# Reordering four engines' work inside one step of a local attention stage

### What does this kernel compute?

```python
x = x + L0_attn(layernorm(x), ...)
x = x + L0_xattn(layernorm(x), ctx_1024, Wq, Wkv, Wc, 64)   # the stage of the change
x = x + L0_ffn(layernorm(x), ...)                           # the recurrence ("steps")
x = x + L1_attn(layernorm(x), ...)
x = x + L1_xattn(layernorm(x), itok, ctx_1024)
x = x + L1_ffn(layernorm(x), ...)

# L0_xattn, w = 64: each chunk of 64 queries sees three chunks of keys
qp = (q @ Wq) / sqrt(8);  k, v = split(kv @ Wkv)
attn = einsum('bcxhd,bzyode->bcxhey', cq, extend(k))
probs = softmax(attn, axis=-1)
out = einsum('bcwhpd,bzdoep->bcwhe', probs, extend(v)).reshape(b, L, dm) @ Wc

# L0_ffn, per row: f, i = sigmoid(...), g = tanh(...)
c = f * c + i * g
```

### What does the change do?

In TensorE's body, the last first scores (`score` of part 3) are issued ahead of `output`, and `turn_again` and `turn_queries` trade places. VectorE does the last `largest` and `place_max`, and then `residual_y`, ahead of the layer norm's statistics, the keys' rest and the cell. ScalarE copies the attention's output (`save_attnT`) ahead of the gates, and `save_again` ahead of `save_queries`. GpSimd's body is unchanged. No instruction is added or taken away.

```diff
@@ VectorE: body(b, four, left)
                     if left >= 1:
                         largest(b + 1, 1 - par, 2)
+                    if left >= 1:
+                        largest(b + 1, 1 - par, 3)
+                        place_max(b + 1, 1 - par)
+                    if inside or b > 0:
+                        residual_y(dve, B, b - 1)
                     if left >= 3:
                         ln_stats(dve, B, b + 3, b + 3)
                     if left >= 2:
                         key_rest_of(b + 2, par)
-                    if inside or b > 0:
-                        residual_y(dve, B, b - 1)
                     if inside or b > 2:
                         cell(b - 3)
-                    if left >= 1:
-                        largest(b + 1, 1 - par, 3)
-                        place_max(b + 1, 1 - par)
                     if left >= 2:
                         key_stack(b + 2, (four + 2) % 4)
@@ ScalarE: body(b, four, left)
                     if left >= 2:
                         save_kv(b + 2, par)
                         save_q(b + 2, par)
+                    if later:
+                        save_attnT(act, B, b - 1)
                     if not isinstance(b, int) or b > 2:
                         squash_gates(b - 3, C.step_bank)
-                    if later:
-                        save_attnT(act, B, b - 1)
                     if left >= 2:
                         save_v(b + 2, (four + 2) % 4)
                     exps_turned(b, 2)
@@
                     exps_sum(b, 1)
+                    if left >= 1:
+                        save_again(b + 1, 1 - par)
                     if left >= 2:
                         save_queries(b + 2, par)
-                    if left >= 1:
-                        save_again(b + 1, 1 - par)
@@ TensorE: body(b, four, left)
                     if left >= 2:
                         turn_v(b + 2, par)
+                    if left >= 1:
+                        score(b + 1, 1 - par, next_four, 3)
                     if later:
                         output(pe, B, b - 1, w_cx[:, :])
-                    if left >= 1:
-                        score(b + 1, 1 - par, next_four, 3)
                     if step or b > 1:
                         turn_step(b - 2, C.step_bank)
                     score_turned(b, par, four, 2)
                     score_turned(b, par, four, 3)
+                    if left >= 1:
+                        turn_again(b + 1, 1 - par, b + 3 if left >= 2 else NB)
+                    score_sums(b, par, four, 1)
+                    weigh(b, four, 2)
                     if left >= 2:
                         turn_queries(b + 2, par)
-                    score_sums(b, par, four, 1)
-                    weigh(b, four, 2)
-                    if left >= 1:
-                        turn_again(b + 1, 1 - par, b + 3 if left >= 2 else NB)
                     weigh(b, four, 3)
                     if left >= 2:
                         score(b + 2, par, after_four, 0)
```

### What does the profiler show before the change?

The page is one execution under the profiler, slowest core; times in us unless marked ns, Lnnn a source line. Parts: engine busy times, 40 slices in busy tenths (PEclk is TensorE's granted clock), DMA queues, the critical chain, the costliest instruction groups (busy, mean ns, idle before and its releaser), DMA issues. The chain is left out here.

```text
span 1272.7 us, 39888 instructions
## 1 busy us (share of the span) xinstructions
PE 1045.8 (82%) x11881; PEld 694.7 (55%) x11897; DVE 921.6 (72%) x3418; ACT 821.3 (65%) x1705; POOL 594.3 (47%) x954
## 2 busy tenths in 40 slices
PE   3788888865788888888866688988987659999998
PEld 1455555543455555555543466666665436666665
DVE  3699999945777777777742488888888657777764
ACT  2699999953677777777752588888886323333331
POOL 6799999912333333333321477777777600000000
PEclk9899999995999999999998799999998879999999
DMA  8200000002100000000002488888886340000000
GB/s 206 56 11 9 10 8 8 2 13 60 33 8 5 6 6 6 6 6 6 7 7 59 145 247 244 253 244 245 245 248 196 111 132 10 9 9 8 8 10 17
DMA packets 109869, 93.03 MB, mean 73 GB/s; under 512 B 9377, under 2 KB 107938, under 8 KB 109522
## 3 DMA queue, kind: packets, MB, share of 16 engines
q1 hardware_dynamic: 108722, 91.43, 24.8%
q10 hardware_dynamic: 1056, 0.48, 0.1%
HBM read 53.87 MB, written 38.01 MB: 72 GB/s over the span
## 5 line engine op out<-in xcount | busy, mean ns | idle before, releaser
L601 PE MATMUL psum<-identb,stacks 128*128 128x128 bf16 x1800 | 138.1, 224 | 63.2 <-DVE stacks L1266 25.9
L905 POOL TENSOR_TENSOR rr<-ms_eps,minus_half 128x32 f32<-128x32 f32 x31 | 168.5, 5436 | 12.9 <-DVE ms_eps L1120 12.3
L601 PEld LDWEIGHTS psum<-identb,stacks 128*128 128x128 bf16 x1800 | 111.5, 100 | 96.3 <-issue 53.6
L1256 DVE TENSOR_REDUCE rowmax<-psum 128x4 f32<-128x768 f32 x128 | 122.6, 958 | 33.5 <-PE psum L2243 33.5
L1449 DVE CUSTOM_DVE_ANT_0 summed<-psum,pos_score 128x128 f32<-128x128 f32 x512 | 117.9, 285 | 35.2 <-DMA pos_score<-skew 13.3
L2033 ACT ACTIVATE pos_rows<-psum 128x512 f32<-128x512 f32 x72 | 43.0, 597 | 137.1 <-PE psum L2623 131.8
L2481 PE MATMUL psum<-consts,summed 128*128 128x128 f32 x512 | 85.0, 291 | 39.0 <-DVE summed L1455 38.9
L1921 ACT ACTIVATE probsT<-psum 128x512 f32<-128x512 f32 x128 | 76.8, 600 | 56.3 <-PE psum L696 30.1
L1455 DVE TENSOR_TENSOR summed<-summed,topmost 128x512 f32<-128x512 f32 x128 | 94.6, 739 | 3.8
L2481 PEld LDWEIGHTS psum<-consts,summed 128*128 128x128 f32 x512 | 59.5, 146 | 63.7 <-DVE summed L1455 50.4
L2647 PEld LDWEIGHTS psum<-w_down,pos_rows 128*128 128x128 f32 x576 | 74.2, 191 | 35.9 <-issue 25.0
(11 more groups left out here) (339 smaller groups left out, 2791.9 us busy)
## 6 DMA issues: line engine op xcount, KB each, us to landing
skew<-pos_rows SPq DMA_DIRECT2D x128, 258.0 KB, 3.4
pos_score<-skew SPq DMA_DIRECT2D x128, 256.0 KB, 3.8
ctxT<-in_ctx_dram SPq DMA_DIRECT2D x1, 2048.0 KB, 8.1
yT<-in_ctx_dram SPq DMA_DIRECT2D x32, 64.0 KB, 1.9
ctxT<-in_ctx_dram SPq DMA_DIRECT2D x32, 64.0 KB, 1.9
out_dram<-X SPq DMA_DIRECT2D x8, 256.0 KB, 2.3
hidden<-in_x_dram SPq DMA_DIRECT2D x27, 64.0 KB, 1.8
pos_rows<-in_ctx_dram SPq DMA_DIRECT2D x25, 64.0 KB, 1.9
```

Of the source, the lines that this page charges most:

```text
L601: last = pe.transpose(turned[:, t, :], stacks[:, which, 2 * t:2 * t + 2, :].rearrange("s h k -> s (h k)"), identb[:, :])
L905: pool.tensor_tensor(out=rr[:, par, :], in0=ms_eps[:, :], in1=minus_half[:, :], op=ALU.pow).then_inc(A.rr, 1)
L1256: dve.tensor_reduce(rowmax[:, par, PT * r:PT * r + PT].rearrange("s (h b) -> s b h", b=2), B.max_space, AX.X, ALU.max, negate=True).then_i ...
```

### What were the times without the change?

| what | value |
|---|---|
| median of 3 runs | 1282.46 us (1274.07 to 1284.29) |
| the profiled execution: time, span | 1274.47 us, 1272.7 us |
| whole span: PE, DVE, ACT, POOL busy | 82%, 72%, 65%, 47% |
| local attention, 400 to 700 us: PE, DVE, ACT, POOL busy | 241.58, 193.01, 198.28, 98.75 us of 300 |
| granted TensorE clock in 400 to 700 us | 0.98 |

### What was predicted before the run?

The prediction took a body as bound by TensorE's order and three waits, which the change only moves; some 30 bodies, each 0.2 us later, add 6 us to 1282.5 us, giving 1288 us, range 1271 to 1298 us.

### Faster or slower?

Change in run time: +1.2%.

The changed kernel takes 1292.95 us (median of 4 runs, 1291.68 to 1297.24) against 1279.32 us for the kernel before in the same comparison (1274.07 to 1284.29). The ratio is 1.0115, with a 95% interval from 1.0082 to 1.0148: it is slower by about 1.2%, 13.6 us. The forecast was 1288 us, with 1271 to 1298 us around it, 6 us more than the time before.

What follows compares the result with a forecast made beforehand.

Steps and rivals of the forecast that it cites:

- ScalarE is free for its two stack copies no earlier than before, although the maxima come early: ScalarE in each body: its free moment stays at 495.36, as the maxima's stack turns at about 493.9, where the queries turned.
- The queries, copied second, hold the first scores back by 0.2 us a body: ScalarE to TensorE: queries ready at about 497.40 instead of 496.38, next first scores at about 497.45 instead of 497.23.
- The 0.93 us saved ahead turns into a wait of about 1 us behind: TensorE: the 0.93 us wait for placed maxima before the second transposition becomes about 1 us waiting for the queries.
- the three waits ahead of it: TensorE's waits per body: 0.34 us for the attention's output, 0.42 us for the residual, 0.93 us for the placed maxima.
- The sum, 30 bodies at 0.2 us each: Whole kernel: some 30 bodies, each 0.2 us later, add 6 us to 1282.5 us.
- The body might shorten by 0.5 us if ScalarE reached its copies earlier: Strongest opposite case: shorter waits before ScalarE's exponentials bring its copies about 0.7 us earlier; kernel ends near 1267 us.
- Chances: Odds for the kernel's time: faster by over 1% 0.16, within 1% 0.64, slower by over 1% 0.20.

### Why the prediction came out with the right sign and under half the size

The main cause: ScalarE copies the maxima's stack ahead of the queries, and the next row's first scores, which head the next turn of the loop, need the queries. With the two copies alone put back in the old order the kernel took 1273.16 us, against 1292.95 us for the change and 1277.56 us before; TensorE's wait for the queries fell from 22.2 to 13.1 us in 200 us. A second cause, as large in the trace, is VectorE's new order in the first four bodies: the 13.8 us that the stage lost are 7.0 us in these four and 7.1 us in the 25 bodies behind them, less 0.3 us at its end.

- **ScalarE is free for its two stack copies no earlier than before, although the maxima come early.** Right. From the first scores to ScalarE's first stack copy a body took 9.15 us before and takes 9.13 us after.
- **The queries, copied second, hold the first scores back by 0.2 us a body.** Right in kind, a little small. From the start of the first copy to the next first scores it was 1.87 us and is 2.18 us, so 0.3 us. After the change the second copy starts 0.91 us behind the first, runs 1.03 us, and another 0.24 us pass until the scores start; the estimate had counted two copies of 1.02 us and 0.05 us. Over the 25 bodies behind the first four the trace shows 7.1 us, 0.28 us each.
- **The 0.93 us saved ahead turns into a wait of about 1 us behind.** Right: 1.23 us for the queries in each body, while the three waits ahead of it went from 31.7 us to 8.7 us in 200 us. A wait was moved, and grew a little.
- **The sum, 30 bodies at 0.2 us each.** This step failed, and with it the size: it took the first four bodies for four more of the loop, worth 0.8 us, and they lose 7.0 us. In them TensorE stood still for the maxima (1.35 us in body 0) and for the queries (1.04 us), and its granted clock fell to 0.50 right after, where the kernel before ran at 1.00. With the old order in the first four bodies alone the kernel took 1280.78 us. Most of it is VectorE's order: a run with VectorE's new order and the two stacks turned and copied as before takes 50.8 us for these bodies, and a run that differs from it there only by VectorE's old order takes 44.3 us. The fallen clock carries only part of the loss: idle products in TensorE's pauses brought its mean there back to 0.93, that of the kernel before, and regained 2.1 of the 7.0 us (the kernel took 1287.01 us). Which of VectorE's moves costs the rest, and by which wait, stays open. By the code the recurrence's products start only in bodies 2 and 3, so that less other work lies between the waits; that this is the reason is argued and not shown.
- **The body might shorten by 0.5 us if ScalarE reached its copies earlier.** Did not happen in the change, but most of the gain was there to be had: with the maxima early and the queries still turned and copied first, a body takes 10.66 us in place of 11.07 us, and the kernel 1268.3 us. In the loop the early maxima helped; what was given up for them cost more. Early maxima in the loop with VectorE's old order in the first four bodies, which these numbers point to, were not run.
- **Chances.** 0.64 stood on a change within 1%, 0.20 on slower by over 1%. The measured ratio, 1.0115, lies just beyond that border, on the side given 0.20; its interval (1.0082 to 1.0148) spans the border.

Perfetto Trace Analysis in the Trainium skill (Optimization Strategy) says that a gap which repeats can mean that there is not enough room for the next tile. No run here shows that: this gap repeats in every body at 1.23 us and shrank to 0.7 us when two copies were exchanged, with the same buffers.

### What carries over to other kernels?

When an in-order engine serves two results, ask for each which instruction heads the other engine's next turn, and serve that one first: here both copies took 1.02 us, and their order alone was worth 15.7 us inside the stage. Taking a wait away is a gain only if the instruction behind it does not then wait longer for what was put off; follow the moved item to its reader before counting. And price the unrolled first bodies by themselves: here four of them lost as much as the 25 that followed.

### What did the runs show of the hardware that was not expected?

The granted clock stood at 0.50 in 321 to 328 us and 0.53 in 328 to 335 us, right behind a stretch in which TensorE was busy for 4.13 of 7 us; in the kernel before, busy for 5.56 of 7 us there, it stood at 1.00 in 321 to 328 us. Added products that nobody reads, which raised the busy time of that stretch to 5.98 us, held it at 0.79 and 0.97. TensorE: Matmul & The Clock Gate in the Trainium skill (Part 1, What's actually happening) says that the throttled state is the default one and that activity releases it; the filled run agrees, with 0.97 in place of 0.53. The busy time of that one stretch does not settle the clock by itself, though: with ScalarE's copies alone put back TensorE was busy for only 3.99 of its 7 us, and the clock behind it was 0.76 and 0.97.

Nor does the clock alone settle the time. With the filled pauses the mean clock of the first four bodies was 0.93, as before the change, and they took 49.3 against 44.4 us; with the copies alone put back it was 0.90, and they took 48.1 us.

ScalarE's two stack copies, 1.02 us each, start only 0.90 to 0.91 us apart (494.31 and 493.40, and so in the other bodies of 480 to 520 us), so back to back two of them take 1.94 us rather than 2.05 us.
